# Row buffers filled in eight pieces from SyncE, and cumulative values by running sums

### What does this kernel compute?

```python
# x: 16 sequences of 512 tokens, 256 channels; 16 heads of 16
L = einsum('bhqd,bhkd->bhqk', q, k) * scale
L_y = einsum('bhqd,bhkd->bhqk', q, k_y) * scale
agg = sum(exp(clip(L_y, -15.0, 15.0)) * mask, axis=-1, keepdims=True) + EPS
r = log(abs(L) + EPS) - log(agg + EPS)
w = softplus(r) * mask                       # mask: lower triangle
A = w / (sum(w, axis=-1, keepdims=True) + EPS)
out = einsum('bhqk,bhkd->bhqd', A, v)
x = x + out @ w_proj.T
...
# experts: each token goes to its best of 16, at most 512 rows per expert
buf = zeros((n_exp, cap, d)).at[idx, safe_pos].add(where(keep, xf, 0.0))
```

### What does the change do?

Both buffers are filled in four pieces each, issued by SyncE: two pieces of the first buffer behind the input of sequence 1, two behind that of sequence 2, the four of the later buffer behind that of sequence 3. The blank row is no tile of its own but the first tile of the second set of outgoing rows; the first write of that set waits for all eight pieces. GpSimd makes two running sums of `v` per sequence (tiles 0 + 1, and 0 + 1 + 2), and `cumulative` takes one product with ones for each tile but the first: 1 + 2 + 2 + 2.

```diff
--- before.py
+++ after.py
@@ -147,6 +147,7 @@
     WIN = 2 * GROUPS
     BANKS, AG_BANK, M_BANK = 5, 5, 6
     E_RING, W_RING = 4, 6
+    ROW_PIECES, LATER_PIECES = 4, 4
     W_AT, SUM_AFTER, LN_AFTER = 30, 3, 1
 
     FORMS = (((0, 0, 0),), ((0, 1, 0), (0, 3, 384)), ((0, 2, 0), (1, 2, 256)), ((1, 0, 0),), ((1, 1, 0), (1, 3, 384)))
@@ -217,13 +218,13 @@
         rx = sb("a_rx", [P, TILES, HEADS, HD])
         shift = sb("a_shift", [P, TILES, HEADS])
         headT = sb("a_headT", [P, 2, SEQ])
+        v_sum = sb("a_v_sum", [P, 2, HEADS, HD + 1])
         av = sb("a_av", [P, TILES, HEADS, HD + 1])
         t1 = sb("a_t1", [P, 2, TILES, HEADS, HD + 1])
         den = sb("a_den", [P, TILES, HEADS])
         rden = sb("a_rden", [P, TILES, HEADS])
         wg_sb = sb("a_wg", [P, DC, EXPERTS])
         bg_sb = sb("a_bg", [P, EXPERTS])
-        blank = sb("a_blank", [P, ROW])
         row = sb("a_row", [P, 2, TILES, ROW])
         zstats = sb("a_zstats", [P, TILES, 6])
         zmv = sb("a_zmv", [P, TILES, 2])
@@ -244,6 +245,7 @@
         target = sb("a_target", [P, TILES])
         row_target = sb("a_row_target", [P, 2, TILES], U32)
 
+        blank = row[:, 1, 0, :]
         o = rx[:, :, :, :].rearrange("p t h d -> p t (h d)")
         oT = xnT
         ps = ctx.enter_context(nc.psum_tensor("a_ps", [P, 8, SEQ], F32))
@@ -256,6 +258,7 @@
         rows_filled = sem("rows_filled")
         later_filled = sem("later_filled")
         v_ones = sem("v_ones")
+        v_sum_step = sem("v_sum_step")
         ln_step = sem("ln_step")
         veps_ready = sem("veps_ready")
         rstd_ready = sem("rstd_ready")
@@ -349,10 +352,24 @@
             sp.dma_start(wg_sb[:, :, :], wg.rearrange("(c p) e -> p c e", p=P)).then_inc(weights_in, 16)
             sp.dma_start(bg_sb[:, :], bg.rearrange("(a e) -> a e", a=1).broadcast_to([P, EXPERTS])).then_inc(weights_in, 16)
             sp.dma_start(x_res[:, :, :], x_t[0]).then_inc(xres_loaded, 16)
+
+            def fill(buf, piece, pieces, done):
+
+                share = NTOK // pieces
+                sp.dma_start(buf[piece * share:(piece + 1) * share, :].rearrange("(p r) w -> p r w", p=P),
+                             blank.unsqueeze(1).broadcast_to([P, share // P, ROW])).then_inc(done, 16)
+
+            sp.wait_ge(blank_ready, START + 3)
             for m in range(1, BATCH + 3):
                 if m < BATCH:
                     filled(sp, "xT", m - 1, 1)
                     sp.dma_start(x_in[:, :, :], x_t[m]).then_inc(x_loaded, 16)
+                if m <= 2:
+                    for piece in (2 * m - 2, 2 * m - 1):
+                        fill(rows, piece, ROW_PIECES, rows_filled)
+                if m == 3:
+                    for piece in range(LATER_PIECES):
+                        fill(rows_later, piece, LATER_PIECES, later_filled)
                 n = m - 3
                 if n >= 0:
                     was_read(sp, "proj", n, 1)
@@ -368,10 +385,9 @@
             pool.wait_ge(v_ones, START + 1)
             pool.memset(v[:, :, :, :, HD:HD + 1], 1.0).then_inc(v_ones, 1)
             pool.memset(earlier[:, 1, TILES, :], 0.0)
-            pool.memset(row[:, :, :, ID + 1:ROW], 0.0)
-            pool.memset(blank[:, :], 0.0).then_inc(blank_ready, 1)
-            pool.wait_ge(blank_ready, START + 1)
-            pool.memset(blank[:, ID:ID + 1], float(2 * NTOK)).then_inc(blank_ready, 1)
+            pool.memset(row[:, :, :, ID + 1:ROW], 0.0).then_inc(blank_ready, 1)
+            pool.memset(row[:, 1, 0, 0:ID], 0.0).then_inc(blank_ready, 1)
+            pool.memset(row[:, 1, 0, ID:ID + 1], float(2 * NTOK)).then_inc(blank_ready, 1)
 
             def clip(n, g):
                 G = GROUPS * n + g
@@ -402,7 +418,7 @@
             def scatter(n):
                 pool.wait_ge(target_ready, START + n + 1)
                 if n == 0:
-                    pool.wait_ge(rows_filled, START + 16)
+                    pool.wait_ge(rows_filled, START + 16 * ROW_PIECES)
                 pool.wait_ge(spared, START + n)
                 apart(pool, c).then_inc(spared, 1)
                 for t in range(TILES):
@@ -432,6 +448,15 @@
                         pool.tensor_copy(rx[:, :, :, :].rearrange("p t h d -> p (t h) d"),
                                          inv2[:, :, :].rearrange("p t h -> p (t h)").unsqueeze(2)
                                          .broadcast_to([P, TILES * HEADS, HD])).then_inc(rx_ready, 1)
+                    if at == 12:
+
+                        was_read(pool, "v", n, 1)
+                        filled(pool, "cum", n - 1, 3)
+                        part = [v[:, n % 2, t, :, 0:HD + 1] for t in range(TILES)]
+                        pool.tensor_tensor(v_sum[:, 0, :, :], part[0], part[1], ALU.add).then_inc(v_sum_step, 1)
+                        pool.wait_ge(v_sum_step, START + 2 * n + 1)
+                        pool.tensor_tensor(v_sum[:, 1, :, :], v_sum[:, 0, :, :], part[2], ALU.add)\
+                            .then_inc(v_sum_step, 1)
                     if at == 44:
                         was_read(pool, "cum", n, 3)
                         was_read(pool, "back", n, 3)
@@ -570,10 +595,13 @@
                 last.then_inc(misc_full, 1)
 
             def cumulative(n, t):
-                out = free("cum", n, t)
-                for s in range(t + 1):
-                    last = pe.matmul(out[:, 0:HEADS * (HD + 1)], upper if s == t else ones,
-                                     v[:, n % 2, s, :, 0:HD + 1], start=(s == 0), stop=(s == t))
+                if t == 0:
+                    pe.wait_ge(v_sum_step, START + 2 * n + 2)
+                out = free("cum", n, t)[:, 0:HEADS * (HD + 1)]
+                last = pe.matmul(out, upper, v[:, n % 2, t, :, 0:HD + 1], start=True, stop=(t == 0))
+                if t:
+                    front = v[:, n % 2, 0, :, 0:HD + 1] if t == 1 else v_sum[:, t - 2, :, :]
+                    last = pe.matmul(out, ones, front, start=False, stop=True)
                 last.then_inc(misc_full, 1)
 
             def heads_turned(n, k):
@@ -672,11 +700,6 @@
                 filled(act, kind, n, i)
                 act.activation(dst, ps[:, bank_of(kind, n, i), :], ACT.Copy).then_inc(act_read, 1)
 
-            act.wait_ge(blank_ready, START + 2)
-            for buf, done in ((rows, rows_filled), (rows_later, later_filled)):
-                act.dma_start(buf.rearrange("(p r) w -> p r w", p=P),
-                              blank[:, :].unsqueeze(1).broadcast_to([P, NTOK // P, ROW])).then_inc(done, 16)
-
             for s in range(FIRST, LAST):
                 for n, g in group(s - LN_AFTER, W_AT):
                     G = GROUPS * n + g
@@ -708,7 +731,6 @@
                     if s - WIN * n == 66:
                         act.wait_ge(below_ready, START + n + 1)
                         act.activation(below[:, :, :], below[:, :, :], ACT.Exp).then_inc(exp_ready, 1)
-            act.wait_ge(later_filled, START + 16)
 
         @block.vector
         def _(dve):
@@ -858,6 +880,9 @@
                 elif kind == "proj":
                     if i == 0:
                         dve.wait_ge(xres_loaded, START + 16 * (n + 1))
+                        if n == 1:
+                            dve.wait_ge(rows_filled, START + 16 * ROW_PIECES)
+                            dve.wait_ge(later_filled, START + 16 * LATER_PIECES)
                         if n >= 2:
                             dve.wait_ge(scattered[n % 2], 16 * TILES * (n // 2))
                             dve.wait_ge(x1_stored[n % 2], START + 16 * (n // 2))
```

### What does the profiler show before the change?

How to read it: one execution, slowest core, us unless ns; L and a number is a source line. 1 busy time by engine, 2 the same in 40 slices (tenths; PEclk the granted TensorE clock), 3 DMA queues, 4 the chain that set the end, 5 groups by cost and what they waited for, 6 DMA issues and landing times. The chain is left out here.

```text
span 3412.9 us, 55722 instructions
## 1 busy us (share of the span) xinstructions
PE 2843.8 (83%) x20352; PEld 2097.7 (61%) x20352; DVE 1918.0 (56%) x3932; ACT 1480.5 (43%) x2587; POOL 1654.0 (48%) x1814
## 2 busy tenths in 40 slices
PE   1899999999999998499993118988898969869998
PEld 1455555555555555399993116868686858759997
DVE  1267776667776766344444867384756635524443
ACT  0566666565665664045441104243333414325443
POOL 1755656666666661367773430102020204557775
PEclk9999999999999998599996558999999989879999
DMA  8501111111111110345442334240414129745452
GB/s 270 168 20 38 32 32 32 32 32 32 32 32 32 44 39 23 106 138 176 146 153 75 129 111 132 59 136 19 157 26 154 41 95 282 235 150 175 143 167 86
DMA packets 225215, 339.79 MB, mean 100 GB/s; under 512 B 37367, under 2 KB 133753, under 8 KB 223472
## 3 DMA queue, kind: packets, MB, share of 16 engines
q1 hardware_dynamic: 187856, 248.75, 23.7%
q10 hardware_dynamic: 20768, 42.21, 4.0%
q0 software_dynamic: 16384, 45.99, 3.6%
HBM read 206.70 MB, written 134.82 MB: 100 GB/s over the span
## 5 line engine op out<-in xcount | busy, mean ns | idle before, releaser
L383 POOL TENSOR_SCALAR a_e<-a_e 128x512 f32<-128x512 f32 x640 | 411.3, 643 | 114.2 <-ACT a_e L691 64.1
L909 DVE TENSOR_TENSOR a_weight<-a_ps,keep 128x512 int32<-128x512 int32 x640 | 396.9, 684 | 88.0 <-PE a_ps L506 88.0
L691 ACT ACTIVATE a_e<-a_ps 128x512 f32<-128x512 f32 x640 | 330.2, 603 | 258.1 <-PE a_ps L481 257.9
L1115 PE MATMUL e_ps<-e_w_halves,e_hT 128*128 128x256 f32 x3072 | 376.1, 284 | 0.0
L1115 PEld LDWEIGHTS e_ps<-e_w_halves,e_hT 128*128 128x128 f32 x3072 | 370.6, 192 | 0.2
L1100 PE MATMUL e_ps<-e_rowsT,e_w_halves 128*128 128x512 f32 x1536 | 359.3, 393 | 4.2 <-DVE e_rowsT L1148 4.2
L685 ACT ACTIVATE a_weight<-a_weight 128x2048 f32<-128x2048 f32 x160 | 305.3, 1908 | 105.2 <-DVE a_weight L909 105.2
L1135 ACT ACTIVATE e_ps<-e_ps,e_b 128x512 f32<-128x512 f32 x256 | 169.4, 662 | 371.4 <-PE e_ps L1100 358.5
L1100 PEld LDWEIGHTS e_ps<-e_rowsT,e_w_halves 128*128 128x128 f32 x1536 | 289.7, 190 | 64.3 <-issue 5.0
L1454 POOL TENSOR_TENSOR s_tbd<-s_qv,head_of 128x2048 f32<-128x2048 f32 x8 | 30.8, 3874 | 552.4 <-ACT s_qv L1682 552.4
L1154 DVE TENSOR_TENSOR e_hT<-e_ps,e_hT 128x512 fp32r<-128x512 f32 x256 | 177.1, 692 | 213.6 <-ACT e_hT L1137 213.6
(11 more groups left out here) (235 smaller groups left out, 5781.4 us busy)
## 6 DMA issues: line engine op xcount, KB each, us to landing
e_w<-in_w SPq DMA_DIRECT2D x64, 1024.0 KB, 10.9
rows<-a_blank ACTq DMA_DIRECT2D x2, 16512.0 KB, 93.3
e_rows<-rows SPq DMA_DIRECT2D x32, 1032.0 KB, 5.1
s_hb<-hT SPq DMA_DIRECT2D x64, 512.0 KB, 4.1
yT<-s_yts SPq DMA_DIRECT2D x64, 256.0 KB, 2.0
o_yT<-yT SPq DMA_DIRECT2D x16, 1024.0 KB, 7.3
a_x<-in_x SPq DMA_DIRECT2D x16, 512.0 KB, 4.7
a_xres<-in_x SPq DMA_DIRECT2D x16, 512.0 KB, 4.2
```

The costliest lines, as they stand in the source:

```text
L383: pool.tensor_scalar(unit, unit, HIGH, LOW, ALU.min, ALU.max).then_inc(clip_step, 1)
L691: act.activation(e_ring[:, G % E_RING, r, :], ps[:, unit_no["E", n, g, r] % BANKS, :], ACT.Exp, scale=0.25).then_inc(exp_done, 1)
L909: dve.tensor_tensor(w_ring[:, G % W_RING, r, :].bitcast(I32), ps[:, unit_no["W", n, g, r] % BANKS, :].bitcast(I32), keep[:, KEEP[g % 5], : ...
L1115: last = pe.matmul(ps[:, 6 + t % 2, 0:D], hT[:, a, j, t * P:(t + 1) * P], w2_halves[:, b, j, :], start=((a, b, j) == terms[0]), stop=((a, ...
```

### What were the times without the change?

| what | value |
| --- | --- |
| time, median of 3 | 3412.7 us (3412.52 to 3412.7) |
| the profiled execution | 3414.67 us, span 3412.9 us |
| TensorE busy over the span | 2843.8 us, 83% |
| VectorE, ScalarE, GpSimd busy | 1918.0, 1480.5, 1654.0 us |
| the two fills of the row buffers | 16512.0 KB each, 93.3 us median from issue to landing |
| rate of all transfers from 20 to 60 us, in slices of 5 us | 296 to 349 GB/s |
| DMA share and rate of 0 to 60 us, 60 to 110, 110 to 170 | 0.81 at 248 GB/s, 1.06 at 313, 0.41 at 114 |
| DMA share and rate of 500 to 800 us | 0.10 at 28 GB/s |

### What was predicted before the run?

The prediction took the first stage as bound at its start by ScalarE's stream, then by TensorE. Start 47 us and products 15 us: 3412.7 - 47 - 15 = 3351 us, between 3341 and 3366.

### Faster or slower?

Change in run time: -1.4%.

The changed kernel takes 3367.6 us (median of 3364.7 to 3370.1), the kernel before 3412.7 us (3412.5 to 3415.5): ratio 0.9863, 95% interval 0.9851 to 0.9876. That is 45 us less, where 62 were forecast, and the median lies 1.6 us above the range.

What follows compares the result with a forecast made beforehand.

Steps and rivals of the forecast that it cites:

- The start: First stage's start: with SyncE issuing the fills, projections start near 23 us instead of 70.24, giving back about 47 us.
- No new wait on SyncE: First batches: each pair of fill pieces queues behind that batch's input; the last four end before the next residual is wanted.
- the feared 107 us of held-up inputs: First three batches: fills in SyncE's queue hold up inputs and residuals for 107 us, 3458 us in all; slower given 0.02.
- The products' gain of 15 us: Attention stage's steady part: three of ten products per sequence go; 15 us counted after waits on ScalarE or GpSimd.
- A product taken away is nearly time, 19.8 us in all: Steady part, TensorE busy 286 of 300 us: three products fewer per sequence, 3 x 16 x 0.413 = 19.8 us.
- Some of it turns into waits, about 5 us: Steady part: some of the products' 19.8 us becomes waits on ScalarE or GpSimd, so 15 us is counted.
- Full clock in the steady part: Steady part: unstated assumption behind the products' 15 us; the forecast has no term for TensorE's clock.

### Why was the prediction right at the start and wrong in the steady part?

**The start: right.** It said that ScalarE's two fill issues hold its queue, that the projections would start near 23 us instead of 70.24, and that this gives 47 us. They start at 23.18, and the first sequence's GpSimd sum comes 45.9 us earlier (177.8 against 223.7). With the fills alone moved and ten products kept, the kernel took 3368.4 us, the change's 3367.6 within the spread; with the fills back in ScalarE's stream and seven products it took 3411.9. This is the main cause of the measured outcome: the fills no longer stand in ScalarE's stream ahead of its first activation.

**No new wait on SyncE: right.** The last four pieces held SyncE for 32.33 us, to 166.85, and its next transfer came at 201.87; the feared 107 us of held-up inputs did not show: the kernel took 3367.6 us, not 3458.

**The products' gain of 15 us: wrong, the times show none.** With the fills left in ScalarE's stream and only the running sums and seven products brought in, the kernel took 3411.9 us against 3411.2, ratio 1.0002 (0.9988 to 1.0016). Three steps of that term stand apart:

- *A product taken away is nearly time, 19.8 us in all.* In TensorE's stream it was worth a little more: 2.12 us for four products against 1.18 for two, 22.6 us over the kernel. The way to it was wrong twice. The forecast took 0.413 us, the duration of an instruction, for a product; instructions follow 0.23 us apart, and a product is two of them. By the Trainium skill, "TensorE: Matmul & The Clock Gate", section "Step-by-step: what each phase is for", the drain of one matmul overlaps the fill of the next; the trace agrees, with 0.39 us an instruction and 2.12 us for eight.
- *Some of it turns into waits, about 5 us.* It was about 8: apart from the wait for the token rows, TensorE waited 22.0 us in ten sequences where it had waited 17.0. The new wait is for GpSimd's clips, 5.5 us in ten sequences. GpSimd's idle 109 of 300 us was an average. From the token rows to that wait it is nearly full (busy 16.1 of 17.7 us, and 16.0 of 17.6 before the change), and TensorE now catches up with it there. The running sums are not the cause: without them the kernel took 3363.6 us and the wait was still there.
- *Full clock in the steady part: taken for granted, and this step failed.* The granted clock was 1.00 over the steady part before, and the sum had no term for it. After the change it fell to 1.2 GHz for 3.4 us behind a wait of 1.94 us for the token rows, in every second sequence. The sequences alternate between 77.8 and 79.0 to 79.2 us where they had been 78.5, which costs 12 us. Four products with unused results in that wait, in the changed kernel, brought the clock back to 1.00, every distance in the steady part to 77.7 us and the time to 3355.9 us. The Trainium skill, same page, section "What's actually happening", says that the throttled state is the default and activity releases it; the trace agrees where the wait is filled, with 1.00 in place of the 0.51 right behind the empty wait. Behind the same wait before the change the clock stayed at 1.00, and there the measurement decides.

The shares add up to 22.6 - 8 - 12 = 3 us by these rounded terms. From the first GpSimd sum of a sequence to the last, single traces show 1147.5 us with ten products and 1144.7 with seven, both with the fills in ScalarE's stream, and 1151.0 and 1148.3 with the pieces in SyncE's: 2.8 and 2.7 us less, near the 3. (Why the pieces cost this stretch 3.5 us was not looked into; between the kernels before and after, it covers the 3.) That the alternation takes nearly all that is left is measured; that it must be so is not shown. The forecast's number was kept near the measured one by the start, not by this term.

**Open.** In their steady part the kernel before has the same wait of 1.93 us in every sequence and no fall of the clock, and so has the one with the fills alone. The wait is needed for the fall (filling it ends it) but isn't enough. The distance between sequences differs (78.5 and 77.7), and with it the point at which each wait comes. No run moved that point alone. A wait for the clips in the sequence before is not needed either: without the running sums the clock fell in two sequences in a row (transposes of 1.54 and 1.95 us) with no such wait between them. And in all three kernels with seven products and the wait left empty, whatever the order of the falls, the mean distance in the steady part is that of the kernel before (78.56, 78.49 and 78.44 us against 78.50). So the saving may be given back as a whole, and not by chance; the reason is open.

### What carries over to other kernels?

Look at what stands in an engine's queue ahead of its first real instruction: the issues of two transfers of 16.9 MB held back the whole kernel there, 46 us at the first sequence and 45 at the end, and in pieces in a queue with room they held back no transfer. Price a matmul that is to be removed by the time from the first to the last of its run, not by an instruction's duration, and count the instructions that one product takes. When the granted clock is 1.00 and TensorE is 95% busy, a saving can still be lost to the clock: compare the distance between iterations and the clock behind each wait, and try idle products that fit the wait, no longer than it.

### What did the runs show of the hardware that was not expected?

- A wait of 1.94 us between long busy stretches was followed by 3.4 us at half the clock; the same wait elsewhere was not. Eight transposes then took 1.97 us instead of 1.09.
- Work with unused results made the changed kernel 11.8 us faster (3355.9 against 3367.6, on two chips; 9 us by the ratios) when it fitted the wait, and the kernel before 16 us slower (3425.3 against 3409.2) when it overran it by about 1.4 us a sequence.
- Issuing the pieces of 4.2 MB held SyncE for 6.52 us for two, and for 32.33 us for four. The four are of one size, and took 0.52, 6.01, 10.58 and 15.08 us in their order, so an issue's time is not set by its own bytes. The two whole fills, twice the bytes of the four, held ScalarE for 53.41 us, of which the first took 0.66.
